# Expert attention: weighed sums and small jobs moved, on even tiles, between the key tile and the query tile

## The diff under test

On even tiles the weighed sum, and the small job if one is there, are issued between the key tile and the query tile; before, both came behind the query tile. On odd tiles a small job stays behind the query tile, and nearly all small jobs are put on even tiles. The second matmul of the tail (`f2`) is cut in two halves of four token tiles, each of which needs half of the masked hidden layer, and VectorE masks it in two operations instead of one.

```diff
-SLOT_ITEMS = {1: ("m", 1), 5: ("r", 1), 17: ("r", 0), 19: ("m", 0)}
-EXTRA_ITEMS = {(0, 0): ("v", 0), (0, 3): ("v", 1), (1, 3): ("x", 0), (1, 7): ("x", 1), (1, 9): ("q", 0),
-               (1, 11): ("q", 1), (1, 13): ("k", 0), (1, 15): ("k", 1), (1, 21): ("s", 0), (1, 23): ("s", 1),
-               (2, 3): ("fxT", 0), (2, 7): ("f1", 0), (2, 9): ("f1", 1), (2, 13): ("f2", 0), (2, 15): ("q", 2),
-               (2, 21): ("q", 3), (3, 18): ("foT", 0), (3, 20): ("fg", 0), (3, 21): ("fg", 1), (3, 22): ("fg", 2)}
+SLOT_ITEMS = {2: ("m", 1), 6: ("r", 1), 14: ("r", 0), 16: ("m", 0)}
+EXTRA_ITEMS = {(0, 0): ("v", 0), (0, 4): ("v", 1), (1, 0): ("x", 0), (1, 4): ("x", 1), (1, 8): ("q", 0),
+               (1, 10): ("q", 1), (1, 12): ("k", 0), (1, 18): ("k", 1), (1, 20): ("s", 0), (1, 22): ("s", 1),
+               (2, 4): ("fxT", 0), (2, 8): ("f1", 0), (2, 10): ("f1", 1), (2, 12): ("f2", 0),
+               (2, 13): ("f2", 1), (2, 18): ("q", 2), (2, 20): ("q", 3), (3, 18): ("foT", 0), (3, 20): ("fg", 0), (3, 21): ("fg", 1),
+               (3, 22): ("fg", 2)}
+HIDDEN_AT = ((2, 9), (2, 11))
...
                 elif kind == "f2":
-                    wait(pe, "f1_live", b + 1)
-                    for t in range(NT):
+                    wait(pe, "f1_live", 2 * b + j + 1)
+                    for t in range(4 * j, 4 * j + 4):
...
                         key_tile(g, n, p)
-                        if more:
-                            if p == 0:
-                                wait(pe, f"k_in{(n + 1) % 2}", 64 * (2 * b + (n + 1) // 2 + 1))
-                                wait(pe, f"q_in{(n + 1) % 2}", 192 * (2 * b + (n + 1) // 2 + 1))
-                            wait(pe, "s2_exp", NTILE * g + p)
-                            query_tile(g + 1, (n + 1) % NH, p)
                         if p % 2 == 0:
                             if p >= 4:
...
                                 values(g, n, p // 2 - 2)
                             elif not (first and n == 0):
                                 values(g - 1, (n - 1) % NH, NSTEP + p // 2 - 2)
-                        if p in items:
+                            if p in items:
+                                read(pe, *prev)
+                                small(b, n, items[p])
+                                prev = (n, b, items[p])
+                        if more:
+                            if p == 0:
+                                wait(pe, f"k_in{(n + 1) % 2}", 64 * (2 * b + (n + 1) // 2 + 1))
+                                wait(pe, f"q_in{(n + 1) % 2}", 192 * (2 * b + (n + 1) // 2 + 1))
+                            wait(pe, "s2_exp", NTILE * g + p)
+                            query_tile(g + 1, (n + 1) % NH, p)
+                        if p % 2 == 1 and p in items:
                             read(pe, *prev)
                             small(b, n, items[p])
...
-            def live_hidden(b):
-                wait(dve, "f1_sb", 2 * b + 2)
-                nc.vector.scalar_tensor_tensor(hx[0:64, :], fT[:, :], 0.0, hx[0:64, :], ALU.not_equal,
+            def live_hidden(b, j):
+                wait(dve, "f1_sb", 2 * b + j + 1)
+                part = hx[0:64, 512 * j:512 * j + 512]
+                nc.vector.scalar_tensor_tensor(part, fT[:, 512 * j:512 * j + 512], 0.0, part, ALU.not_equal,
                                                ALU.mult).then_inc(s["f1_live"], 1)
```

More of the change, by code:

```diff
@@ L1534, in read @@
             wait(engine, "f1_sb", 2 * (b - 1) + j + 1)
-        elif kind == "f2":
+        elif kind == "f2" and j == 1:
             wait(engine, "y_sb", b)
@@ L1712, in tail @@
                 elif kind == "f2":
-                    wait(pe, "f1_live", b + 1)
-                    for t in range(NT):
+                    wait(pe, "f1_live", 2 * b + j + 1)
+                    for t in range(4 * j, 4 * j + 4):
                         last = nc.tensor.matmul(ps_m[:, D * t:D * t + D], hx[:, P * t:P * t + P], tw.fw("fc2"),
                                                 start=True, stop=True)
-                    last.then_inc(s["f2_mm"], 1)
+                    if j == 1:
+                        last.then_inc(s["f2_mm"], 1)
                 elif kind == "foT":
@@ L1825, in _ @@
             values(g, NH - 1, NSTEP - 1)
-            for item in [("r", 1), ("fxT", 0), ("f1", 0), ("f1", 1), ("f2", 0), ("foT", 0), ("fg", 0), ("fg", 1), ("fg", 2)]:
+            for item in [("r", 1), ("fxT", 0), ("f1", 0), ("f1", 1), ("f2", 0), ("f2", 1), ("foT", 0), ("fg", 0), ("fg", 1), ("fg", 2)]:
                 read(pe, *prev)
@@ L2148, in body @@
                                 norm_step(mixed, 2 * (b - 1), MIXED_AT.index((n, p)))
-                            elif (n, p) == (2, 11):
-                                live_hidden(b - 1)
+                            elif (n, p) in HIDDEN_AT:
+                                live_hidden(b - 1, HIDDEN_AT.index((n, p)))
                             elif (n, p) in OUT_AT:
@@ L2172, in _ @@
                 norm_step(mixed, 2 * b, k)
-            live_hidden(b)
+            live_hidden(b, 0)
+            live_hidden(b, 1)
             live_out(b)
```

## The computation

```python
sx = jnp.einsum('bsh,ndh->bnsd', x, hl_w) + hl_b[None, :, None, :]
pad = sx == 0
q = jnp.einsum('bnsd,neod->bneso', sx, wq)
k = jnp.einsum('bnsd,nod->bnso', sx, wk)
v = jnp.einsum('bnsd,nod->bnso', sx, wv)
scores = jnp.einsum('bnesd,bntd->bnest', q, k) * d ** 0.5 + causal
att = jax.nn.softmax(scores, axis=-1)
qkv = jnp.einsum('bnest,bntd->bnesd', att, v)
qkv = jnp.where(pad[:, :, None], 0.0, qkv)
...                       # gate over the experts, sum, residual, layer norm -> f_n
fx = f_n.reshape(b, s, nh, d)
pm = fx == 0
hx = jnp.where(pm, 0.0, fx @ fc1_w.T + fc1_b)
hx = jax.nn.relu(hx)
hx = jnp.where(pm, 0.0, hx @ fc2_w.T + fc2_b)
hx = layernorm(hx + fx, fnorm_g, fnorm_b)
...                       # gate over the heads
```

## Baseline

| | |
|---|---|
| time, median of 3 (lowest, highest) | 3975.14 us (3973.4, 3994.14) |
| the profiled execution: its time, its span | 3969.85 us, 3968.2 us |
| busy over the span: PE, DVE, ACT, POOL | 88%, 66%, 50%, 32% |
| window 1980 to 2480 us: PE, DVE, ACT busy | 470.74, 415.67, 323.33 us |
| granted TensorE clock in that window | 0.98 of full speed |

### Its profile

How to read it: one execution, slowest core, us unless ns; L and a number is a source line. 1 busy time by engine, 2 the same in 40 slices (tenths; PEclk the granted TensorE clock), 3 DMA queues, 4 the chain that set the end, 5 groups by cost and what they waited for, 6 DMA issues and landing times.

```text
span 3968.2 us, 65994 instructions
## 1 busy us (share of the span) xinstructions
PE 3508.8 (88%) x25468; PEld 1892.0 (48%) x25468; DVE 2600.4 (66%) x4041; ACT 2000.5 (50%) x2844; POOL 1285.1 (32%) x1924
## 2 busy tenths in 40 slices
PE   8877788885999997599999999999999999999994
PEld 5367444433555554344444444444444444444442
DVE  0156355544555443588888888888888888888882
ACT  0033344441333332266666666666666666666662
POOL 0023211101111111224444544445444454444545
PEclk9955699995999997699999999999999999999996
DMA  6300000000000000222212221222221222222210
GB/s 246 136 0 0 1 0 0 0 0 0 1 0 0 0 0 8 41 41 42 42 34 41 44 44 35 38 44 41 44 39 35 42 44 41 39 39 41 42 31 6
DMA packets 64239, 131.28 MB, mean 33 GB/s; under 512 B 38233, under 2 KB 38361, under 8 KB 61913
## 3 DMA queue, kind: packets, MB, share of 16 engines
q1 hardware_dynamic: 63979, 127.73, 14.8%
HBM read 38.48 MB, written 4.19 MB: 11 GB/s over the span
## 4 chain that ended last, share of the span: by engine, by line
PE 37%; DVE 12%; ACT 6%; issue 4%; POOL 1%; SPq 0%; DMA 0%; POOLq 0%; DVEq 0%
PE exp_ps_o L1662 11%; PE exp_ring L1646 9%; DVE exp_neg_max L1956 7%; PE exp_ring L1623 6%; ACT exp_probs L1840 5%; PE exp_ps_m L1693 3%; PE exp_ring L1635 2%; PE exp_ps_m L1749 1%; PE exp_ps_m L1715 1%; PE exp_ps_m L1677 1%; DVE exp_oT L1981 1%; PE exp_ps_m L1710 1%; DVE exp_q_lo L1993 1%; ACT exp_fT L1875 1%; PE exp_ps_m L1725 1%
## 5 line engine op out<-in xcount | busy, mean ns | idle before, releaser
L1956 DVE TENSOR_REDUCE exp_neg_max<-exp_ring 128x2 f32<-128x1024 f32 (+3 forms) x1536 | 1448.8, 953 | 299.4 <-PE exp_ring L1635 194.5
L1840 ACT ACTIVATE exp_probs<-exp_ring 128x1024 f32<-128x1024 f32 (+3 forms) x1536 | 1226.2, 809 | 663.2 <-PE exp_ring L1646 654.6
L2193 POOL TENSOR_SCALAR_AFFINE_SELECT exp_probs<-exp_probs 128x256 f32<-128x256 f32 x1024 | 417.7, 409 | 1217.3 <-ACT exp_probs L1840 1212.3
L1646 PE MATMUL exp_ring<-exp_q,exp_k 64*128 64x512 f32 (+3 forms) x3072 | 717.7, 444 | 50.0 <-DVE exp_neg_max L1956 43.2
L1623 PE MATMUL exp_ring<-exp_k,exp_q 63*128 63x512 f32 (+3 forms) x3072 | 605.0, 379 | 98.8 <-ACT exp_probs L1840 74.1
L1662 PE MATMUL exp_ps_o<-exp_probs,exp_v 128*32 128x512 f32 (+3 forms) x6144 | 667.0, 506 | 3.8 <-POOL exp_probs L2193 3.0
L1646 PEld LDWEIGHTS exp_ring<-exp_q,exp_k 64*128 64x128 f32 x3072 | 305.9, 185 | 637.9 <-DVE exp_neg_max L1956 308.1
L1623 PEld LDWEIGHTS exp_ring<-exp_k,exp_q 63*128 63x128 f32 x3072 | 307.2, 189 | 201.7 <-ACT exp_probs L1840 126.2
L1635 PE MATMUL exp_ring<-exp_masks 64*128 64x128 bf16 x4096 | 309.1, 224 | 0.0
L1198 DVE TENSOR_REDUCE att_neg_max<-att_ps_s 128x1 f32<-128x1024 f32 x128 | 156.4, 1222 | 139.1 <-PE att_ps_s L1036 138.2
L1060 PE MATMUL att_ps_o<-att_probs,att_v 128*65 128x512 f32 x512 | 237.8, 592 | 0.0
(11 more groups left out here) (302 smaller groups left out, 5027.9 us busy)
## 6 DMA issues: line engine op xcount, KB each, us to landing
tok_x<-x SPq DMA_DIRECT2D x16, 2176.0 KB, 8.4
exp_q<-exp_q_hi SPq DMA_DIRECT2D x512, 64.0 KB, 2.4
exp_k<-exp_k_hi SPq DMA_DIRECT2D x128, 128.0 KB, 2.4
exp_q<-exp_q_lo SPq DMA_DIRECT2D x256, 64.0 KB, 2.3
exp_k<-exp_k_lo SPq DMA_DIRECT2D x128, 64.0 KB, 2.4
exp_live<-exp_sees SPq DMA_DIRECT2D x256, 32.0 KB, 2.0
exp_q<-exp_m_rows SPq DMA_DIRECT2D x256, 4.0 KB
out<-exp_o SPq DMA_DIRECT2D x16, 256.0 KB, 2.7
```

The source lines that it names most:

```text
L1646: last = nc.tensor.matmul(slot[:, e, 0:w], k_in[n][64 * e:64 * e + 64, P * kb:P * kb + P], q_in[n][j][64 * e:64 * e + 64, q0:q0 + w], star ...
L1840: nc.scalar.activation(probs[:, step % 3, 2 * j:2 * j + 2, 0:w], ring[(2 * p) % 3][:, :, 0:w], ACT.Exp, scale=float(DH) ** 0.5).then_inc(s ...
L1956: nc.vector.tensor_reduce(neg_max[:, c, 2 * j:2 * j + 2, qb], ring[(2 * p + 1) % 3][:, :, 0:w], axis=AX_X, op=ALU.max, negate=True).then_i ...
L2193: nc.gpsimd.affine_select(block, block, pattern=[[0, 2], [1, P]], base=0, channel_multiplier=-1, compare_op=ALU.is_ge, fill=zero).then_inc ...
```

## Expected

It took TensorE, busy 94% in expert attention, as the bound: 257 us plus some 30 us of new waits for maxima, against at most 127 us given back, net +125 to +160 us. Forecast 4095 us, range 4000 to 4180.

## Timing with the edit

Slower: a run takes 9.3% more time than it did.

The changed kernel takes 4341.39 us (median of 4 runs, 4338.16 to 4351.64) against 3975.23 us: a ratio of 1.0929, 95% interval 1.0907 to 1.095. The change costs 366 us. The profiled execution has a span of 4349.6 us against 3968.2, 381 us more, and all of it lies in the last stage, from 1480 us to the end.

What follows compares the result with a forecast made beforehand.

Steps and rivals of the forecast that it cites:

- The filler leaves the gap in which the maximum is made: Expert attention, even query tile to next even key tile: only two tiles, about 0.3 us each, remain; 0.67 us idle.
- The weighed sum and the small job now fill the exponential's gap: Before an even query tile: they fill the 1.62 us gap, 0.68 us idle, so most of the exponential's share goes.
- Both parts of the filler count: Even query tile to next even key tile: a weighed sum and sometimes a small job leave; no separate sizes given.
- What comes back is at most 127 us: Expert attention stage: TensorE's waits for exponentials and maxima together cost about 127 us, the most that can be given back.
- A 512-wide step waits 0.67 us, 257 us in all: Even key tiles after wide query tiles: 0.67 us idle on six of twelve steps per head, 64 heads, 257 us.
- The two 384-wide steps add some 30 us, the narrower ones nothing: Even key tiles after 384-column query tiles (maximum 0.95 us): some 30 us more; no term for narrower steps.
- The same work takes TensorE the same time: Last stage: nothing taken out, same tiles, sums and small jobs; no term for a change in TensorE's busy time.
- The rival, that VectorE comes early enough to the maxima and the kernel gains: Last stage: only the exponential's wait goes, 76 us, for 3900 us; chance of faster by over 0.5%: 0.14.

## Review

### Why the prediction was right in direction and wrong in size

The kernel became slower by 9.3%, 4341.39 us against 3975.23 us, and the main cause is one wait: the key tile of an even tile needs the PSUM banks whose maximum VectorE is taking, and the work that used to run meanwhile was moved to the other side. Between an even query tile and the next even key tile, the maximum's gap, only two tiles are left; the moved work lies between an odd key tile and the next even query tile, the exponential's gap. TensorE's wait for these maxima rose from 43.2 us to 413.1 us. With only the even maxima cut to 128 columns the changed kernel took 3917.36 us, with only the odd ones cut 4305.04 us.

The prediction had the cause and forecast 4095 us, some 120 us more than before; its own terms add up to 130 to 160 us, and the two profiled executions differ by 381 us. Two steps failed. All waits for maxima other than those of even key tiles behind 512-wide query steps were put at 30 us and measured 141 us. And TensorE's time for the same work was taken as unchanged, but its busy time rose by 65 us, of which an estimate puts 57 us or more down to a lower granted clock.

- *The filler leaves the gap in which the maximum is made*: right, and shown. The prediction named this wait as the one that would grow.
- *The weighed sum and the small job now fill the exponential's gap*: right for the sum; with it alone moved the wait for the exponential is gone. In the kernel before, a small job behind an odd query tile already lay in both gaps at once, as that place is between an odd key tile and the next even query tile as well as between an even query tile and the next even key tile. So moving the jobs took them out of the maximum's gap and gave the exponential's little that it had not had. The wait for the exponential with the small jobs alone moved was 101.0 us, before 74.1 us.
- *Both parts of the filler count*: right, and more sharply than it was put. The weighed sum alone moved gave 4057.74 us, the small jobs alone moved 4008.44 us, against 3970.09 us: 88 and 38 us. Both together cost 366 us. With the jobs alone moved, the sum still lies in the gap and the wait for maxima is 13.6 us; with the sum alone moved it is 176.0 us; with both moved, and the gap bare on nearly every step, 413.1 us.
- *What comes back is at most 127 us*: about right. The wait on the exponential, 74.1 us, went entirely; the old waits together were 117 us.
- *A 512-wide step waits 0.67 us, 257 us in all*: right. The 384 even key tiles behind such a step waited 272.3 us, 0.71 us each. Part of that is luck: 348 of them waited 0.78 us each, longer than was put, and 36 did not wait. The longest of these waits, 0.92 us, is that between 2618.10 and 2619.92 us: there the maximum starts 0.54 us behind the query tile's start, and not 0.40.
- *The two 384-wide steps add some 30 us, the narrower ones nothing*: this failed. Behind 384-wide steps the even key tiles waited 59.6 us, behind 256-wide ones 41.7 us, behind 128-wide ones 11.5 us, and before odd key tiles, for which nothing was put, the wait was 28.0 us: 141 us. At 2623.04 in the trace after a 512-wide key tile waited 0.46 us for a maximum over 512 elements, two tiles of 256 columns: a narrow maximum is shorter, but so are the tiles ahead of the key tile.
- *The same work takes TensorE the same time* (nothing is taken out, and no other term stands in the sum): this failed too. Its busy time in the stage rose by 65 us for the same matmuls. By the trace's record of the granted clock it stood at its lower level for 231 us of the stage before and for 372 us after, and TensorE was busy in 132 and 264 us of these. An estimate from this: 57 us, if work at the lower level takes 1.78 times as long, as a weighed sum does there (1.51 against 0.85 us), or 66 us, if it takes twice as long. Why the clock fell more often stays open. Waits other than those for maxima and exponentials, which the sum leaves out, added 20 us: that of the weighed sum for VectorE to empty its bank rose from 0.8 to 26.5 us, and that of a small job for VectorE to read the second matmul's output out of the one bank of the small jobs from nothing to 17.1 us, while some small ones went.
- *The rival, that VectorE comes early enough to the maxima and the kernel gains*: it did not happen. With the even maxima cut to 128 columns the kernel was 1.3% faster than before, so the rival rested on how long that maximum takes; but the kernel before was not run with short maxima, and part of the gain may be the cut's.

That the two halves of the second matmul, or the small jobs on even tiles, caused the loss by themselves is ruled out by the run that kept both and put only the sum back: 4008.44 us.

The maximum's length follows its size: it took 0.421 us over 256 elements and 1.221 us over 1024, so 0.80 us for 768 elements, 1.04 ns each. The Trainium skill, "VectorE: DVE Perf Modes" (The perf-mode tier table), says that `tensor_reduce` has only the one-times mode; the slope here, about one element per cycle of the 0.96 GHz that the page states, agrees.

### What to carry to other kernels

In a ring of buffers with two consumers, each reuse closes a loop: tile, consumer, next tile. Before moving filler work into the gap of one loop, count what is left in the gap of the other, from the start of the tile to the end of its consumer, and set it against the issue time of what still lies between; here 1.82 us stood against about 0.9 us. Here the filler belonged beside the longer consumer, the maximum of 1.22 us and not the exponential of 1.02 us: of the four placements that were run, the one with both kinds of filler in the maximum's gap is the fastest (3975.23 us, with the small jobs in both gaps), one kind moved gave 4008.44 and 4057.74 us, and both moved 4341.39 us. And price every width of step, since the tiles that cover a short consumer are short too. The Trainium skill, "Perfetto Trace Analysis" (Optimization Strategy), advises to find the gaps on the most-contended engine and the semaphore that blocks them; in this trace that points at the right gap (the exponential's, 74 us), and the run shows that closing it opened one of 413 us.

### What the runs showed that was not expected

The granted clock fell for short stretches in both kernels, longer in the kernel after. There (windows: length, busy PE, PEld, DVE, ACT, POOL, clock, DMA share, GB/s):

```profile
2300.00:2365.00 65.00, 53.06 (x499) 27.14 (x497) 47.39 (x74) 38.79 (x54) 24.52 (x45) 1.00 0.17 33
2365.00:2380.00 15.00, 13.95 (x77) 6.11 (x75) 9.30 (x13) 6.25 (x9) 7.75 (x9) 0.54 0.33 58
2380.00:2400.00 20.00, 16.61 (x148) 7.91 (x148) 13.72 (x23) 12.69 (x17) 8.16 (x13) 1.00 0.01 2
```

For some 14 us TensorE ran at the lower of its two levels (1.2 of 2.4 GHz), after 65 us in which it was busy 53 us with many waits. In it a weighed sum of 384 columns took 1.51 us, at full clock 0.85 us:

```profile
2350.29 0.85 PE L1664 MATMUL exp_ps_o<-exp_probs,exp_v 128*32 128x384 f32 x8
```

```profile
2368.17 1.51 PE L1664 MATMUL exp_ps_o<-exp_probs,exp_v 128*32 128x384 f32 x8
```

Over the whole stage, by the trace's record, the clock stood at the lower level for 372 us, before for 231 us, and TensorE was busy in 264 and in 132 us of these. An estimate from this: if its work takes twice as long there, half of the difference, 66 us, is longer busy time, and if it takes 1.51 / 0.85 = 1.78 times as long, 57 us; the measured busy time is 65 us longer. What made the clock fall more often stays open. From 1800 us to the end its mean was 0.95, before 0.97, and 0.96 with the even maxima cut to 128 columns, where the waits are few, so the waits alone do not explain it.

And two moves that each cost 1.0% and 2.2% cost 9.3% together: they fill in for each other, and neither alone would have told what the pair does.
